# Scan stage: four of 32 products of B and du on GpSimd with scans in place, and VectorE's other work placed by step

**Trace summary.** How to read it: one execution, slowest core, us unless ns; L and a number is a source line. 1 busy time by engine, 2 the same in 40 slices (tenths; PEclk the granted TensorE clock), 3 DMA queues, 4 the chain that set the end, 5 groups by cost and what they waited for, 6 DMA issues and landing times. The chain is left out here.

```text
span 1889.3 us, 20341 instructions
## 1 busy us (share of the span) xinstructions
PE 1694.4 (90%) x7632; PEld 725.4 (38%) x7632; DVE 1458.1 (77%) x2014; ACT 1035.4 (55%) x1289; POOL 480.0 (25%) x273
## 2 busy tenths in 40 slices
PE   5798798898878458999999999999999879999997
PEld 2233333433333212333333333333332456666665
DVE  2979998998999387888888888888885335555555
ACT  3768577767756203666666666666667522222221
POOL 2756666866777434000000000000000100000000
PEclk9898998998998757999999999999999969999999
DMA  2000000000000132411111111111000000000000
GB/s 69 1 1 1 0 1 0 29 17 0 28 17 1 45 83 73 101 23 25 28 28 26 25 25 28 30 23 25 12 1 2 1 1 0 6 6 7 12 6 12
DMA packets 32361, 38.60 MB, mean 20 GB/s; under 512 B 7040, under 2 KB 19592, under 8 KB 32264
## 3 DMA queue, kind: packets, MB, share of 16 engines
q1 hardware_dynamic: 32264, 37.31, 9.1%
HBM read 26.94 MB, written 9.96 MB: 20 GB/s over the span
## 5 line engine op out<-in xcount | busy, mean ns | idle before, releaser
L1191 DVE TENSOR_REDUCE mpiece<-banks 128x1 f32<-128x512 f32 x1024 | 639.9, 683 | 92.8 <-PE banks L1021 89.7
L1143 ACT ACTIVATE probs<-psS 128x1024 f32<-128x1024 f32 x512 | 496.2, 1021 | 252.0 <-PE psS L1037 251.6
L1021 PE MATMUL banks<-k_stack,q_stack 96*128 96x512 bf16 x1024 | 366.1, 397 | 47.1 <-DMA k_stack<-scratch 37.0
L397 POOL TENSOR_TENSOR state<-state,cbc 128x1024 f32<-128x1024 f32 x128 | 308.9, 2419 | 165.7 <-DVE state L785 151.6
L1037 PE MATMUL psS<-q_stack,k_stack 128*128 128x512 bf16 x1024 | 305.6, 381 | 4.1 <-DMA q_stack<-m_parts 3.0
L785 DVE TENSOR_TENSOR_SCAN state<-dA,psB 128x1024 f32<-128x1024 f32 x128 | 292.7, 2287 | 4.4
L1047 PE MATMUL banks<-probs,vq 128*32 128x512 f32 x2048 | 273.3, 605 | 0.0
L501 PE MATMUL psY<-state,ident 128*128 128x512 f32 x512 | 261.5, 636 | 3.0 <-POOL state L397 2.0
L1487 ACT ACTIVATE gate<-psA 128x512 f32<-128x512 f32 x128 | 76.4, 597 | 255.5 <-PE psU L1459 255.5
L1021 PEld LDWEIGHTS banks<-k_stack,q_stack 96*128 96x128 bf16 x1024 | 81.7, 97 | 349.4 <-DVE mpiece L1191 247.0
L635 ACT ACTIVATE dA<-delta,a_neg 128x1024 f32<-128x1024 f32 x128 | 146.8, 1147 | 85.1 <-DVE state L785 84.8
(11 more groups left out here) (194 smaller groups left out, 1333.0 us busy)
## 6 DMA issues: line engine op xcount, KB each, us to landing
q_stack<-scratch SPq DMA_DIRECT2D x144, 64.0 KB
k_stack<-scratch SPq DMA_DIRECT2D x144, 64.0 KB
scratch<-parts SPq DMA_DIRECT2D x36, 128.0 KB
out<-xs SPq DMA_DIRECT2D x8, 256.0 KB, 2.3
scratch_v<-conv_w SPq DMA_DIRECT2D x6, 256.0 KB, 2.0
v_all<-scratch_v SPq DMA_DIRECT2D x3, 512.0 KB, 8.9
scratch<-probs SPq DMA_DIRECT2D x6, 256.0 KB
w<-in_w1T SPq DMA_DIRECT2D x1, 1024.0 KB, 11.5
```

The lines of the kernel that those rows point to most:

```text
L397: nc.gpsimd.tensor_tensor(state[:, j % STATES, :], state[:, j % STATES, :], cbc[:, j % CSLOTS, :], ALU.mult).then_inc(hc_ready, 1)
L1021: nc.tensor.matmul(next_slot(), q_stack[0:KM, s, h, q * P:(q + 1) * P], k_stack[0:KM, s, h, half * HB:(half + 1) * HB], start=True, stop=T ...
L1143: nc.scalar.activation(probs[:, u % 2, pair, :], psS[:, pair, :], ACT.Exp, scale=SCALE).then_inc(exp_done, 1)
L1191: nc.vector.reduce_max(mpiece[:, i % 2, n:n + 1], next_slot(), AX).then_inc(slot_emptied, 1)
```

**Old kernel.**

| | us |
|---|---|
| median of 3 runs (lowest to highest) | 1894.87 (1891.7 to 1899.12) |
| the profiled execution's own time | 1891.12 |
| its span in the profile | 1889.3 |
| TensorE busy in the span | 1694.4 (90%) |
| VectorE busy | 1458.1 (77%) |
| ScalarE busy | 1035.4 (55%) |
| GpSimd busy | 480.0 (25%) |

**Computes.**

```python
x = x + layernorm(mamba(layernorm(x)))
x = x + layernorm(attention_and_experts(layernorm(x)))

# the core of mamba, per batch; d is a channel, n a state
dA  = exp(delta * A)                    # [l, d, n]
dBu = delta * B * u                     # [l, d, n]
h_t = dA_t * h_(t-1) + dBu_t            # scan over l = 1024 tokens
y   = sum_n(h * C) + u * D
y   = (y * silu(res)) @ out_w.T
```

**Modification.** In steps 10, 15, 21 and 26 of each batch's 32, psB is not used. TensorE broadcasts B into the banks of psC two steps ahead, ScalarE copies it into the slot of `state` that this step's scan will fill, GpSimd multiplies it there by du, and VectorE scans in place: `state` is both input and output of the scan. In the other 28 steps the product stays on VectorE.

VectorE's other work is now placed by step and not by pairs of steps. The sums over channels and the sums of squares stand in `beside_scan`, between the product and the scan of a step; the centring, the products with D (`add_du`) and the gate (`gate`), the split and the delta stand in `behind_scan`, after the scan. Chains of two dependent instructions are thereby parted by others, with semaphores of their own. The split writes its two lower parts in rows 0 to 63, with one copy of 64 rows where there were two of 32, and its three instructions lie behind steps 23, 24 and 25. The core of the diff:

```diff
+        MIDDLE_ROWS, LOWEST_ROWS, BOTH_ROWS = slice(0, 32), slice(32, 64), slice(0, 64)
...
-        GATE, NORM_Y, NORM_F, NORM_R, SPLIT, DELTA = (8, 0), 4, 7, 9, 11, (13, 14)
+        NORM_Y, NORM_F, NORM_R, DELTA = 4, 7, 9, (13, 14)
...
+        POOLED = (10, 15, 21, 26)
...
+        ADD_1, GATE_1, ADD_0, GATE_0 = 1, 2, 17, 18
+        Y_MEAN, Y_CENTRE, Y_SQUARE = 9, 9, 11
+        F_MEAN, F_CENTRE, F_SQUARE = 15, 15, 17
+        R_BEGIN, R_SQUARE = 19, 21
+        SPLIT, DELTA_AT = (23, 24, 25), (27, 29)
...
                         for j in range(b * STEPS + 2 * n, b * STEPS + 2 * n + 2):
+                            if j + 2 < B * STEPS and pooled(j + 2):
+                                pool.wait_ge(pB_ready, pooled_upto(j + 2) * NB)
+                                dBu = state[:, (j + 2) % STATES, :]
+                                nc.gpsimd.tensor_tensor(dBu, dBu, du[:, b % 2, (j + 2) // NS % NH2, :], ALU.mult).then_inc(pdBu_ready, 1)
                             pool.wait_ge(cbc_ready, (j + 1) * NB)
                             pool.wait_ge(scans, j + 1)
                             nc.gpsimd.tensor_tensor(state[:, j % STATES, :], state[:, j % STATES, :], cbc[:, j % CSLOTS, :], ALU.mult).then_inc(hc_ready, 1)
...
+                def broadcast_pooled(j, c):
+                    b, n = j // STEPS, j % NS
+                    bank = next_bank(pB_ready, (pooled_upto(j) - 1) * NB + c + 1)
+                    nc.tensor.matmul(bank, sel[:, n, :], stack[:, b % 2, half(c)], start=True, stop=True).then_inc(pB_done, 1)
...
                         if j + 1 < B * STEPS:
-                            broadcast_b(j + 1)
+                            if not pooled(j + 1):
+                                broadcast_b(j + 1)
                             for c in range(NB):
                                 broadcast_c(j + 1, c)
+                            if pooled(j + 2):
+                                for c in range(NB):
+                                    broadcast_pooled(j + 2, c)
                         if j >= LAG:
                             sum_states(j - LAG)
...
+                def copy_b(j):
+
+                    act.wait_ge(y_done, j - STATES + 1)
+                    for c in range(NB):
+                        act.wait_ge(pB_done, (pooled_upto(j) - 1) * NB + c + 1)
+                        nc.scalar.activation(state[:, j % STATES, half(c)], next_bank(), ACT.Copy).then_inc(pB_ready, 1)
...
                                 copy_c(j + 1)
+                                if pooled(j + 2):
+                                    copy_b(j + 2)
...
                     if after:
-                        if n == SPLIT:
+                        st = stack[:, nxt % 2, :]
+                        if s == SPLIT[0]:
 
                             dve.wait_ge(bank_used, emptied_by(b, ROWS))
-                            st = stack[:, nxt % 2, :]
-                            ch.chain(nc.vector.tensor_tensor(rows, rows, st, ALU.subtract))
-                            for r in (32, 64):
-                                ch.chain(nc.vector.tensor_copy(st[r:r + 32, :], rows[r:r + 32, :]))
-                            nc.vector.tensor_tensor(st[64:96, :], rows[64:96, :], st[64:96, :], ALU.subtract).then_inc(stack_ready, 1)
-                        elif n in DELTA:
-
-                            h = DELTA.index(n)
+                            nc.vector.tensor_tensor(rows[BOTH_ROWS], rows[BOTH_ROWS], st[BOTH_ROWS], ALU.subtract).then_inc(rows_ready, 1)
+                        if s == SPLIT[1]:
+                            dve.wait_ge(rows_ready, 2 * nxt + 1)
+                            nc.vector.tensor_copy(st[BOTH_ROWS], rows[BOTH_ROWS]).then_inc(rows_ready, 1)
+                        if s == SPLIT[2]:
+                            dve.wait_ge(rows_ready, 2 * nxt + 2)
+                            nc.vector.tensor_tensor(st[LOWEST_ROWS], rows[LOWEST_ROWS], st[LOWEST_ROWS], ALU.subtract).then_inc(stack_ready, 1)
+                        if s in DELTA_AT:
+
+                            h = DELTA_AT.index(s)
...
+                    for step in range(STEPS):
+                        h, j = step // NS, b * STEPS + step
+                        if j % NS == 0:
+                            dve.wait_ge(du_ready, j // NS + 1)
+                        if not pooled(j):
+                            dve.wait_ge(bB_done, in_place(j))
                             nc.vector.tensor_tensor(psB[:, j % 2, :], du[:, b % 2, h, :], psB[:, j % 2, :], ALU.mult).then_inc(dBu_ready, 1)
-                            dve.wait_ge(dBu_ready, j + 1)
-                            dve.wait_ge(dA_ready, j + 1)
+                        beside_scan(step, b, b >= 1, b + 1 < B)
+                        if pooled(j):
+                            dve.wait_ge(pdBu_ready, pooled_upto(j))
+                            dBu = state[:, j % STATES, :]
+                        else:
+                            dve.wait_ge(dBu_ready, in_place(j))
                             if j >= STATES:
                                 dve.wait_ge(y_done, j - STATES + 1)
-                            nc.vector.tensor_tensor_scan(state[:, j % STATES, :], dA[:, j % SLOTS, :], psB[:, j % 2, :],
-                                                         0.0, ALU.mult, ALU.add).then_inc(scans, 1)
-                        other_work(n, b, b >= 1, b + 1 < B)
-                other_work(GATE[1], B, True, False)
+                            dBu = psB[:, j % 2, :]
+                        dve.wait_ge(dA_ready, j + 1)
+                        nc.vector.tensor_tensor_scan(state[:, j % STATES, :], dA[:, j % SLOTS, :], dBu,
+                                                     0.0, ALU.mult, ALU.add).then_inc(scans, 1)
+                        behind_scan(step, b, b >= 1, b + 1 < B)
+                add_du(B - 1, 1)
+                gate(B - 1, 1)
```

More of the change, by code:

```diff
@@ L172, in scan_layer @@
         rstd_ready = sem("a_rstd_ready")
-        vch = sem("a_vch")
+        mean_ready = sem("a_mean_ready")
+        pB_done = sem("a_pB_done")
+        pB_ready = sem("a_pB_ready")
+        pdBu_ready = sem("a_pdBu_ready")
+        rows_ready = sem("a_rows_ready")
         xn_ready = sem("a_xn_ready")
@@ L257, in scan_layer, with pooled, pooled_upto, in_place @@
         LOWEST = {0: (1, 0), 1: (1, 1), 3: (1, 2), 4: (1, 3)}
-        def norm_x(b):
-            return 10 if b < 0 else 0
+        POOLED = (10, 15, 21, 26)
+        def pooled(j):
+            return j % STEPS in POOLED
+        def pooled_upto(j):
+            return sum(pooled(i) for i in range(j + 1))
+        def in_place(j):
+            return j + 1 - pooled_upto(j)
+        ADD_1, GATE_1, ADD_0, GATE_0 = 1, 2, 17, 18
[3 more added lines that the diff above has]
+        SPLIT, DELTA_AT = (23, 24, 25), (27, 29)
+        def norm_x(b):
+            return 10 if b < 0 else 1
+        def X_MEAN(b):
+            return 2 * norm_x(b) + 1
+        def X_CENTRE(b):
+            return 2 * norm_x(b) + 1
+        def X_SQUARE(b):
+            return 2 * norm_x(b) + 3
         def split_piece(table, n, b):
@@ L696, in constants, with begin_norm @@
                     assert c0.n == CONST_V
-                ch = Count(dve, vch, 0)
                 norms = 0
-                def centre(src):
+                def begin_norm():
                     nonlocal norms
@@ L706, in centre, with mean @@
                     norms += 1
-                    ch.chain(nc.vector.reduce_sum(ssum[:], src, AX))
+                def mean(src):
+                    begin_norm()
+                    nc.vector.reduce_sum(ssum[:], src, AX).then_inc(mean_ready, 1)
+                def centre(src, k):
+                    dve.wait_ge(mean_ready, k)
                     nc.vector.scalar_tensor_tensor(out=cen[:], in0=bc(ssum, QT), scalar=-1.0 / DIM, in1=src,
@@ L713, in mean_square, with add_du @@
                     nc.vector.reduce_sum(ssum2[:], sqr[:], AX).then_inc(var_ready, 1)
-                def gated(b, h):
+                def add_du(b, h):
                     dve.wait_ge(y_done, (b * NH2 + h + 1) * NS)
@@ L720, in gated, with gate, beside_scan @@
                                                    in1=psY[:], op0=ALU.mult, op1=ALU.add).then_inc(y_used, 1)
+                def gate(b, h):
                     dve.wait_ge(y_used, b * NH2 + h + 1)
                     nc.vector.tensor_tensor(sres[:, b % 2, h, :], xx[:, b % 2, h, :], sres[:, b % 2, h, :], ALU.mult).then_inc(yz_ready, 1)
[L724 to L732, removed]
+                means = 0
+                def beside_scan(s, b, before, after):
+                    nonlocal norms, means
+                    prev, later = b - 1, b + 2
+                    if later < B and s == X_MEAN(b):
                         if later:
@@ L736, in other_work @@
                             dve.wait_ge(x0_load, 16)
[L737 to L740, removed]
+                        mean(xs[:, later * QT:(later + 1) * QT, :])
+                        means += 1
```

(48 more changed lines are left out.)

**Effect.** The edit cost 2.3% of the run time.

| | before | after |
|---|---|---|
| median, us | 1895.8 | 1937.41 |
| ratio to before (95% interval) | | 1.0226 (1.0191 to 1.0261) |
| profiled execution, us | 1891.12 | 1933.75 |
| span in the profile, us | 1889.3 | 1932.0 |
| VectorE busy, us | 1458.1 | 1462.9 |

One of the four runs after took 3399.45 us and is left out of the ratio, while the median counts all four; the other three lie between 1933.75 and 1938.41 us, with a median of 1936.41.

A forecast was written before the change was run, and what follows sets the result against it. VectorE was taken to set the pace of the scan stage. About 27 us gained, less 8 for scans in place and 4.5 for waits, left about 14.5 us: 1880 us predicted, range 1864 to 1895 us.

The forecast's parts named there:

- VectorE sets the pace of the scan stage: Scan stage: VectorE is busiest, 159.45 of 172.00 us per batch; 16 multiplications of 1.21 us leave it, 19.4 us.
- Work put between product and scan hides about 2 us of waits: VectorE, scan stage: other work placed between multiplication and scan hides some 2 us of waits between dependent instructions, an estimate.
- Each scan in place loses about 0.5 us to GpSimd: VectorE's 16 scans reading two SBUF operands: 0.5 us lost each, 8 us, mostly starting ahead of GpSimd's next product.
- One copy less in the split is worth 5.1 us: Split into stacks on VectorE: one copy instead of two in three batches saves 3 x 1.70 = 5.1 us.
- New waits cost 4 to 5 us: Scan stage: late TensorE (psB at step 27) and its new wait for ScalarE's copies give back 4 to 5 us.
- The way to a slower kernel: Each scan in place waits out a GpSimd product, 39 us against 27 gained: about 1907 us; slower by over 0.5%: 0.12.

**Why the prediction was wrong.**

The kernel was forecast at 1880 us, 15 us faster than before; it took 1937.41 us, 42 us slower (ratio 1.0226, interval 1.0191 to 1.0261).

**The main cause is where the sums of squares of the norms were put.** They stood behind the scan of a step and now stand between the product and the scan. The square they sum is made by ScalarE at the end of a pair of steps, behind the exponential dA that the previous scan releases. VectorE reaches the sum with nothing left to do and waits: 35.6 us in 11 places, where it was 4.7 us. With these sums moved behind the scan again, and all else of the change in place, the kernel took 1894.11 us, as before (ratio 0.9999). That is the whole loss of 42 us: 27.6 us of it were the wait for the squares, 3.9 a wait for GpSimd's products, and 9.8 went into three groups of instructions with two SBUF operands (the product with the gate and the two subtractions of the split), which took that much less time.

The steps of the prediction, one by one:

- *VectorE sets the pace of the scan stage, and four products per batch leave it, 19.4 us; what the stage gains, the kernel gains.* This held as a count: the products went from 155.3 to 136.0 us. The stage did pass its time on to the end, but it was 47 us longer.
- *Work put between product and scan hides about 2 us of waits.* This is the step that failed. The product and its scan followed each other 0.03 to 0.04 us apart in the timeline before, 4.4 us over all 128 scans, and with work between only some of them 3.4 us were left over 112 scans: next to nothing was hidden. The prediction did not ask of each moved instruction what it waits for. The sums of squares wait for ScalarE, whose square comes at its own place in ScalarE's order, which the change left as it was. Ahead of the scan they cost 39 us without the products on GpSimd and 42 us with them. The rest of the new order did gain: with the sums behind the scan and no work on GpSimd the kernel took 1875.86 us, ratio 0.9911.
- *Each scan in place loses about 0.5 us to GpSimd, 8 us in all, since it mostly starts ahead of GpSimd's next product.* The mechanism was right, the size was not, nor the reason given for it: they took 3872 ns against 2286, 1.59 us each and 25.4 us in all. It was GpSimd that mostly started first: 12 of the 16 scans took 4.33 to 4.44 us, and only the four of step 21 took 2.27 to 2.28. In the change, a product of B and du ended at 247.46 us, the first of three products with C stood next, and the scan in place issued at 248.46 us took 4.43 us.
- *One copy less in the split is worth 5.1 us.* The price of 1.70 us was a mean of two different durations: in each batch one copy took 2.72 us beside a product of GpSimd and the other 0.68. The copies did fall, from 10.2 to 2.0 us. But the subtractions around them, which read two SBUF operands, rose from 1.20 and 1.22 us each to 2.53 and 3.13. Per batch the split took 1.20 + 2 x 1.70 + 1.22 = 5.8 us before and 2.53 + 0.66 + 3.13 = 6.3 us after: no gain. Without the products on GpSimd and with the sums of squares behind the scan it took 1.45 + 0.66 + 1.22 = 3.3 us, so there the gain was real, and larger than forecast.
- *New waits cost 4 to 5 us.* They were larger: VectorE waited 8.7 us for GpSimd's products ahead of the scans in place, and 28.9 us for psB where it had been 22.7, about 15 us together.
- *The way to a slower kernel is that each scan in place waits out a whole GpSimd product.* That happened in good part, and the products on GpSimd alone, in the old order, gave 1912.60 us (ratio 1.0094). But it is the smaller cause: with it alone undone and the new order kept, the kernel still took 1917.09 us.

The products on GpSimd were forecast as a gain of 19.4 - 8 - 4.5 = 7 us and are a loss of 16 to 19 us by themselves. The order with the sums of squares behind the scan is a gain of about 16, so the two nearly cancel. Of the 18 us that the products cost in the old order, about 8 hang on the second SBUF operand of the scan: when VectorE scanned from psB in these steps, with GpSimd's products still made and waited for, the kernel was 10.6 us slower than before and not 18.5. The rest lies in waits of VectorE for TensorE and ScalarE; how it divides between them was not settled.

A scan with two SBUF operands took 2.29 us while GpSimd was idle, and mostly 3.50 or about 4.4 us when it was issued during a product of GpSimd. The Trainium skill states this rule in "SBUF — State Buffer", section "Who interferes with whom": a VectorE instruction with two SBUF inputs contends with a GpSimd instruction that reads SBUF, and the one that starts later blocks until the other has ended. The trace agrees: a scan issued 1.00 us into a GpSimd product of 2.36 us took 3.50 us and ended 2.14 us behind it, close to its whole 2.29 us.

**What to carry to other kernels.**

Before an instruction is moved ahead in an engine's order, ask what it waits for and where that stands in the other engine's own order; a place that the program's dependences allow is not yet a place where the operand is there in time (39 to 42 us here). Moving work from VectorE to GpSimd is worth only what is left after the moved work's new operand places: if it turns a PSUM operand into a second SBUF operand, the instruction that stayed can lose more than was taken away (25.4 us against 19.3 here). The Trainium skill warns of this in "Perfetto Trace Analysis", section "Optimizing Scalar/DVE Operations": moving operations between these two engines might not help, as they share a read port. The runs here agree: 18 us were lost, and about 8 of them hung on the second SBUF operand.

**What the runs showed of the hardware that was not expected.**

What a VectorE instruction loses to a product of GpSimd that runs beside it stands inside its duration (a scan of 2.29 us lasts 4.43), not in the idle time before it. So a mean duration can be half waiting. The copies of 32 rows of the split had a mean of 1.70 us, from 0.68 and 2.72; the one copy of 64 rows took 0.66 us in a place where GpSimd was not in the way, and the subtractions beside it now carry the wait instead (2.53 and 3.13 us, where it had been 1.20 and 1.22).

The collision also works the other way. Around the scan in place at 248.46 us in the change, three products of GpSimd took 9.94 us together; three in a row took 7.00 us in the timeline before, beside a scan that read psB.
